# Two-layer cross-attention and expert network on one core: projections turned, parts stacked by on-chip transfers, heads in 64-row tiles

### What does this kernel compute?

```
x = x + cross_attention0(layernorm(x), ctx)       # 16 heads of 8, scores / sqrt(8)
x = x + experts0(layernorm(x))                    # 8 experts of 256, relu squared, top 2 of 8 by a router
x = x + norm(cross_attention1(ctx, layernorm(x)) + layernorm(x)) * gamma + beta
y = layernorm(x)
a = rmsnorm(y + self_attention(y))                # 16 heads of 8, rotated queries and keys, 512 keys
x = x + rmsnorm(a + swiglu_shared(a) + sum over 8 experts of weight * (h @ W2[e]))
```

### What does the change do?

Queries and keys are projected turned (features on the partitions, in the order head-of-pair, feature, pair): `QS` and `KP` take the place of `QP`, `SPLITQ`, `QT`, `KV`, `KVC`, `SPLITK`, `KT` and `KTC`. The three parts are whole planes of 128 rows and 512 tokens (`qpl`, `kpl`, `cpl`), written by contiguous operations; six transfers of 128 KB from SBUF to SBUF, issued by SP, put a plane into its slots of `qT` or `kT` (8 slots of 8 rows, 64 rows for a head). A pair of heads is one step: its two heads lie in rows 0 to 63 and 64 to 127, and each score matmul is 64 rows deep. The maxima come in 8 blocks in place of 24; each goes by one transpose, one copy and one transfer into its slot. `ST` fills two banks and has one exponential over both. `scores` and `probs` become one ring of 3 two-bank buffers, `pairs`, which the experts use too; `FY` takes two experts in one step. Half of the experts' squares go to ScalarE. There are 3 buffers of `pT` in place of 2. The later loads are issued by ScalarE. The order is new: batch 0 runs ahead of batch 1 through the layers. The weights of the second key and value projection are multiplied together on the chip once (`KVW`).

```diff
-    if kind == "SMAX":
-        return ["scores"]
-    if kind == "ST":
-        return ["probs"] * (HG // 2)
+    if kind in ("SMAX", "ST", "FH", "FY", "SO", "RO", "KP") or step[:2] == ("QS", 2):
+        return ["pairs"]
...
+            def slot(stack, s, width, first=0, n=HP):       # SP
+                return bass.AP(stack, s * HP * width + first * width, [[8 * HP * width, 16], [width, n], [1, width]])
+            def stack(to, planes, part_of, width, high, mid, low, landed):
+                for part, ready in enumerate((high, mid, low)):
+                    sp.wait_ge(*ready)
+                    for s, k in enumerate(part_of):
+                        if k == part:
+                            sp.dma_start(slot(to, s, width), planes[part][:, :]).then_inc(landed, 16)
+            def MTR(step, layer, b, c):
+                sp.wait_ge(*misc.read(step))
+                sp.dma_start(slot(qT[b], ROW_OF_MAX[layer], N, first, n), mpl[m % 2][0:16 * n, :]).then_inc(max_stacked[m % 2], 16)
...
+            def SMAX(step, layer, b, p, t):                  # TensorE, first step of a batch
+                    pe.wait_ge(q_stacked[b], 96 * 3)
+                    pe.wait_ge(k_stacked[b], 96)
...
+                    for e in range(2):
+                        r = slice(64 * e, 64 * e + 64)
+                        last = mm(ps[:, e, :], qT[b][r, p, t * P:(t + 1) * P], kT[b][r, p, :])
+            def ST(step, layer, b, p, kt):
+                if p % CHUNK[layer] == 0 and kt == 0:
+                    pe.wait_ge(*max_turn(layer, b, p // CHUNK[layer]))
+                for e in range(2):
+                    r = slice(64 * e, 64 * e + 64)
+                        last = mm(ps[:, e, :], kT[b][r, p, kt * P:(kt + 1) * P], qT[b][r, p, :])
...
+            def ST(step, layer, b, p, kt):                   # ScalarE
+                if n >= PT_BUFS and p % 2 == 0:
+                    act.wait_ge(done["PV"], n - PT_BUFS + 1)
+                nc.scalar.activation(pT[n % PT_BUFS][0:rows_, 2 * (p % 2):2 * (p % 2) + 2, :], pair_ps(step)[0:rows_, :, :],
+                                     ACT.Exp, scale=SCALE[layer]).then_inc(pairs.read_sem(step), 1)
...
+            def split(planes, r, mid_done, mid_turn, low_done):   # VectorE
+                V_.tensor_copy(planes[1][:, :], r[:, :]).then_inc(mid_done, 1)
+                tt(planes[2][:, :], r[:, :], planes[1][:, :], ALU.subtract).then_inc(low_done, 1)
+            def rotate(step, b, planes, high, high_turn):
+                tt(turned[b][:, :], ps[:, 0, :], cosT, ALU.mult)
+                tt(rest[b][:, :], ps[:, 1, :], sinT, ALU.mult).then_inc(pairs.read_sem(step), 1)
+                link(tt(turned[b][:, :], turned[b][:, :], rest[b][:, :], ALU.add))
+                V_.tensor_copy(planes[0][:, :], turned[b][:, :]).then_inc(high, 1)
+                link(tt(rest[b][:, :], turned[b][:, :], planes[0][:, :], ALU.subtract))
...
+    XT n0 1, QS 0 1, SMAX 0 0 0 0, SMAX 0 0 1 0, SMAX 0 0 2 0, FILL k0, LOAD wb, SMAX 0 0 3 0, SMAX 0 0 4 0,
+    OTR 0 1 3, NORM n2 0, XT n2 0, XT z0 1, QS 1 0, OP 0 1, STAT n1 1, NORM n1 1, SMAX 1 0 0 0, SMAX 1 0 1 0,
+    SMAX 1 1 6 0, KP 0, QS 2 0, SMAX 1 1 7 0, MCH 1 1 0, MTR 1 1 0, SMAX 2 0 0 0, SMAX 2 0 0 1, SMAX 2 0 0 2,
+    PV 2 1 3 3, OC 2 1 3, OTR 2 1 2, OTR 2 1 3, GH 0 1, XT z2 1, SO 0, OP 2 1, STAT r1 1, NORM r1 1, RO 0 0 0,
```

1227 lines of the change are left out of this document (599 added, 628 removed).

### Where does the old version spend its time?

One profiled execution on the slowest core, in us unless ns is written; L12 is line 12 of the kernel. 1 busy time (PEld: TensorE's weight loads), 2 busy tenths in 40 slices (PEclk: granted clock), 3 DMA queues, 4 the chain that ended last, 5 costly groups with the idle time before them and its releaser, 6 DMA issues.

```text
span 414.7 us, 5656 instructions
## 1 busy us (share of the span) xinstructions
PE 337.5 (81%) x2020; PEld 175.8 (42%) x2020; DVE 317.8 (77%) x786; ACT 209.3 (50%) x343; POOL 103.2 (25%) x76
## 2 busy tenths in 40 slices
...
DMA packets 1899, 7.46 MB, mean 18 GB/s; under 512 B 208, under 2 KB 336, under 8 KB 1488
## 3 DMA queue, kind: packets, MB, share of 16 engines
...
...
## 4 chain that ended last, share of the span: by engine, by line
PE 51%; DVE 22%; ACT 11%; issue 9%; POOL 4%; DMA 1%; SPq 0%; POOLq 0%; DVEq 0%; ACTq 0%
PE scores_ps L580 19%; PE probs_ps L580 13%; PE out_ps L580 10%; DVE mx L1101 7%; ACT pT L892 5%; PE misc_ps L580 2%; PE scores_ps L675 2%; DVE Z L947 2%; PE scores_ps L665 2%; ACT kT L863 1%; DVE qT L1091 1%; DMA rows<-in_rows 1%; ACT qT L880 1%; DVE mcat L1116 1%; POOL rstd L513 1%
## 5 line engine op out<-in xcount | busy, mean ns | idle before, releaser
L892 ACT ACTIVATE pT<-probs_ps 128x512 f32<-128x512 f32 (+1 forms) x192 | 103.9, 593 | 40.3 <-PE probs_ps L580 38.4
L1101 DVE TENSOR_REDUCE mx<-scores_ps 128x2 f32<-128x1024 f32 (+1 forms) x96 | 100.4, 1076 | 22.6 <-PE scores_ps L580 22.3
L513 POOL TENSOR_TENSOR rstd<-var,consts 128x4 f32<-128x4 f32 x14 | 15.4, 1097 | 272.8 <-DVE var L969 143.6
L580 PE MATMUL probs_ps<-qT,kT 128*128 128x512 bf16 x128 | 42.8, 390 | 4.7 <-ACT pT L892 1.6
L543 POOL TENSOR_SCALAR pT<-pT 77x1024 f32<-77x1024 f32 x16 | 44.1, 2773 | 6.0 <-ACT pT L892 5.7
L580 PE MATMUL scores_ps<-XT,f 128*128 128x512 f32 x96 | 44.8, 596 | 0.7 <-ACT XT L824 0.7
L580 PE MATMUL scores_ps<-kT,qT 128*128 128x512 bf16 x128 | 37.6, 389 | 8.0 <-DVE mx L1101 5.7
L580 PE MATMUL out_ps<-pT,V 128*32 128x512 f32 x256 | 37.4, 604 | 0.0
L917 ACT ACTIVATE kT<-scores_ps 128x1024 f32<-128x1024 f32 x16 | 16.4, 1024 | 32.3 <-PE scores_ps L580 32.3
L580 PEld LDWEIGHTS probs_ps<-f0y,kT 128*128 128x128 f32 x256 | 30.5, 192 | 4.8 <-issue 4.0
L580 PE MATMUL probs_ps<-qT,kTc 128*77 128x512 bf16 x64 | 23.7, 436 | 9.7 <-ACT pT L892 5.0
...
## 6 DMA issues: line engine op xcount, KB each, us to landing
...
X<-in_x SPq DMA_DIRECT2D x2, 256.0 KB, 4.7
...
out<-ACC SPq DMA_DIRECT2D x2, 256.0 KB, 2.0
```

Source lines behind the costliest of these rows:

```text
L513: return pool.tensor_tensor(out, a, c, op)
L580: return nc.tensor.matmul(out, lhsT, rhs, start=start, stop=stop)
L892: nc.scalar.activation(pT[n % 2][0:parts_, 2 * half + k, :], probs_ps[probs.buf(step, k)][0:parts_, :], ACT.Exp, scale=SCALE[layer]).then_ ...
L1101: V_.tensor_reduce(dst, src, AX.X, ALU.max).then_inc(scores.read_sem(step), 1)
```

### How fast was the old version?

| | |
|---|---|
| runs | 413.04, 413.5, 415.81 us; median 413.5 us |
| the profiled execution | span 414.7 us; the page gives no other time for it |
| busy | PE 337.5, DVE 317.8, ACT 209.3, POOL 103.2 us |
| granted TensorE clock, mean | 0.945 |
| instructions | 5656 |

### Did it help?

Faster: a run takes 8.6% less time than it did.

The changed kernel takes **379.09 us** (median of 4 runs, 376.74 to 398.20) against 414.28 for the kernel before beside it: ratio 0.914 (95% interval 0.908 to 0.920). Forecast were 350 us, range 318 to 388: the side and the range hold, but of the 64 us expected 35 came. The first profiled execution of the changed kernel was granted a clock of 0.79 in the mean and took 398.2 us, so the profile read here is that of a second set of runs of the same kernel (377.13 us median, ratio 0.912, interval 0.910 to 0.915; profiled execution 377.15, span 375.4, clock 0.85).

The account below looks back on a forecast made before the run. No engine is full; TensorE and VectorE lead by turns, tied by two one-bank buffers. Five stretches, mostly the leading engine's sum over its earlier share, 20 + 62 + 80 + 125 + 64 = 351, gave 350 us, range 318 to 388.

Parts of the forecast that it names:

- Side by side: Score matmuls on TensorE: a pair's two 64-row tiles run in parallel, 0.24 us a pair, 0.10 per shape switch.
- tiles in turn: Score pairs on TensorE, one matmul after the other: 0.44 us a pair, some 8 us more in self attention, 358.
- ScalarE and VectorE: Busy time over the whole kernel: VectorE falls to 250 us, ScalarE to about 170, an exponential takes 1.02.
- rival 1: Whole kernel: VectorE is kept full and nothing waits, so the leading sums alone give 319 us; chance 0.10.
- rival 4: Self attention: maxima and exponentials alternate on the one shared ring, 220 us in place of 125, ending at 445; chance 0.09.
- Self attention: Stretch with the other half of cross attention: VectorE leads with 114 us, TensorE 84; divided by 0.91 gives 125.
- Layer 0: Stretch from the first maximum, with batch 0's experts: TensorE leads with 58 us; divided by 0.94 gives 62.
- Cross attention: Stretch to self attention's first step, with batch 1's experts: VectorE leads with 63 us; divided by 0.79 gives 80.
- The start: Kernel start to the first maximum: 20 us, from 30, with 2.4 for issue and landing of the stack.
- Rows of maxima at nothing: Transfers of maxima rows before the first scores of a block: covered by over 3 us of other steps, costed at nothing.
- The end: Last stretch: TensorE has 53 us plus the 11 by which the stretch exceeded its TensorE before, 64.
- Rival 3: Middle two stretches: half of TensorE's work runs at 1.2 GHz, together 26 us more, 376; chance 0.07.

Follow-up runs that it names:

- e9_warm_start: Changed kernel plus 22 matmuls with overwritten results in TensorE's waits of the first 36 us: 376.41 us (0.911).
- e2_no_transfer: Changed kernel without the stack transfers of layer 1's queries and self attention's queries and keys; TensorE still waits for the low plane: 374.14 us (0.904).
- e5_filler: Changed kernel plus 32 float32 matmuls with overwritten results at the six places where TensorE waits longest: 376.6 us (0.910).
- e11_loads_later: Changed kernel with GpSimd's memsets moved, expert and layer 1 weight loads behind the first four exponentials, and filler matmuls in layer 1's cross attention: 371.17 us (0.894).
- e4: Changed kernel, order only: batch 1's last cross-attention maximum and its parts before both rotations on VectorE, two score steps before self attention: 379.2 us (0.913).
- e6: Changed kernel with the four rotations' sum, remainder and low plane moved from VectorE to GpSimd, their two casts to ScalarE: 385.6 us (0.930).
- e7: Changed kernel, order only: last three quarters of batch 0's cross attention earlier, between batch 1's experts: 386.35 us (0.932).
- e8_memsets: Changed kernel with GpSimd's start memsets moved: layer 0's context cleared while constants load, the rest after the second query's low plane: 379.99 us (0.916).
- e1_in_turn: Changed kernel with both score matmuls of a head pair reading the same 64 rows, so they cannot run side by side: 454.68 us (1.092).

### Why was the prediction right, and where it missed?

The mechanism was right and three terms of the sum were mis-sized: above all the shares by which the leading engine's work was divided in the first two stretches after the start (0.94 came out 0.84, 0.79 came out 0.68), and the start itself (20 us came out 25). By the steps of the prediction:

- **Side by side**: right, 0.22 us against 0.24 taken, and 0.09 against 0.10 for the switch. The aside that tiles in turn would cost 8 us held for their durations (6.4) and failed for half-filled rows (78), for it left the clock out. The Trainium skill, "TensorEngine Tiling (Array Packing)", Key Properties, says that tiles run in parallel and that a change of tiling mode drains the engine; both durations agree.
- **ScalarE and VectorE**: 1.03 us an exponential, 163.6 us in all against 170; VectorE 262 against 250, at most 88% of a stretch of self attention, so rival 1, a full VectorE, is out. The ring did what the forecast hoped: the maxima lost 4.0 us beside 74.3, so rival 4 is out.
- **Self attention** came out at 126.4 against 125, but not by its working: VectorE had 103 us, not 114, and TensorE 106, not 84, at a clock of 0.83. Two errors met, and the agreement is luck. Nor does one engine lead all of it: VectorE has 64.2 of the first 73.4 us, and TensorE 49.2 of the last 53.0, at full clock. Where the clock is 0.50 (188.6 to 217.2) VectorE is idle for 3.5 of 28.6 us; no run with the tiles in pairs gave the clock back there, so what it costs is open.
- **Layer 0, 62 against 74.5**, is the larger miss. TensorE's sum was nearly right (58 against 62.8); the divisor, 0.94, failed: TensorE is idle for 11.7 us where the share allowed 3.7. The share was read from a stretch in which transposes of further queries ran beside the maxima (1.91 us at 34.42), and these the change removes. And a block of maxima was one group of four heads, so that the first scores with keys on the partitions came 6.1 us behind the first maximum; now it is all of a batch, and they come 10.7 us behind it. In these 10.7 us TensorE idles for 6.0, 4.25 of them for the block's parts and its row. It also runs at 1.2 GHz until 46.5 us, worth 3.2 at most between these scores and the first expert (e9_warm_start).
- **Cross attention, 80 against 89.1**: VectorE's sum (63 against 60.6) was right and the share, 0.79, came out 0.68. The stacks that the share was to hold cost 3.6 us (e2_no_transfer), the clock in the hole 1.5 (e5_filler, e11_loads_later). The rest, some 4, is put down to the chain of the hole, which TensorE's 39 us of experts just before leave uncovered; e4, e6 and e7 speak against VectorE's amount of work and found no better order, but which link could be shortened was not tried.
- **The start, 20 against 25**: VectorE waited for GpSimd's memsets and, had it not, for the loads. The forecast took 2.0 us of landing, called an upper end, from a store at the kernel's end, where the DMA engines are 3% busy; the changed kernel's stacks land in 2.6 in the median, a stack's six transfers take SP 3.77 us to issue where the forecast had 0.43 each, and in e8_memsets scores come 9.5 us behind the plane, beside DMA engines that are 95% busy.
- **Rows of maxima at nothing**: not in layer 0, as above. TensorE's four waits for their parts are 14.4 us, 8.5 of it in the hole; e4 took that one away and won nothing, for two waits of 6.8 and 2.9 took its place.
- **The end, 64 against 60.4**: TensorE has 50.8 us there, not 53 (the terms as listed give 54), and 9.6 idle for the 11 taken over.
- **Rival 3** named 376 us, near what came, but by luck: its condition came true (0.80 and 0.83 in the middle stretches), its price did not in the cross stretch, 13 us there against some 2; in self attention, where it had another 13, no run tested it. The Trainium skill, "TensorE: Matmul & The Clock Gate", Part 1, has the low clock as the default that work releases; e5_filler agrees (0.80 to 0.94 with fillers alone) and shows that the release is worth little where another chain sets the pace. e1_in_turn does not: 102 us without a gap, on 64 rows at a time, left the clock at 0.50.
